# The first 16 heads of the attention, taken into the last 16 tiles of layer one's experts

**Profiler page.** How to read it: one execution, slowest core, us unless ns; L and a number is a source line. 1 busy time by engine, 2 the same in 40 slices (tenths; PEclk the granted TensorE clock), 3 DMA queues, 4 the chain that set the end, 5 groups by cost and what they waited for, 6 DMA issues and landing times.

```text
span 426.3 us, 10086 instructions
## 1 busy us (share of the span) xinstructions
PE 407.9 (96%) x3213; PEld 322.0 (76%) x3213; DVE 331.1 (78%) x1135; ACT 236.5 (55%) x596; POOL 217.2 (51%) x208
## 2 busy tenths in 40 slices
PE   7899999999999999999999989989999999999995
PEld 4756999889999999766666668548777886565684
DVE  5886899989977667768999999974788874544896
ACT  3383243334533344679999972553777776733731
POOL 2114587777834322068886520067776740477720
PEclk9999999999999999959999999999999999999998
DMA  6947688889999999638977979013666653333312
GB/s 223 396 162 264 195 276 254 278 234 285 296 304 290 311 312 306 205 75 238 207 151 176 231 247 288 1 50 99 175 186 184 183 167 101 101 101 110 98 62 74
DMA packets 42275, 84.17 MB, mean 197 GB/s; under 512 B 7137, under 2 KB 27105, under 8 KB 41585
## 3 DMA queue, kind: packets, MB, share of 16 engines
q1 hardware_dynamic: 30656, 60.99, 43.9%
q0 software_dynamic: 9936, 20.85, 19.8%
q10 hardware_dynamic: 1632, 1.71, 1.3%
HBM read 65.81 MB, written 15.60 MB: 191 GB/s over the span
## 4 chain that ended last, share of the span: by engine, by line
PE 76%; DVE 18%; issue 3%; DMA 2%; POOL 1%; ACT 1%; ACTq 0%; DVEq 0%
PE ps L1171 15%; PE ps L1122 7%; PE ps L1187 7%; PE ps L1368 6%; PE ps L1291 5%; PE ps L1149 4%; PE ps L1266 4%; PE ps L966 3%; PE ps L1379 3%; PE ps L1108 3%; PE ps L950 2%; DVE til L1649 2%; DVE til L1655 2%; PE ps L1160 2%; PE ps L1336 2%
## 5 line engine op out<-in xcount | busy, mean ns | idle before, releaser
L546 POOL DMA_INDIRECT til<-xn_rows,gidx x71 | 72.2, 1017 | 87.0 <-PE ps L1160 39.5
L1171 PEld LDWEIGHTS ps<-til,experts 128*128 128x128 f32 x752 | 91.0, 192 | 5.1 <-DVE til L1647 2.2
L1171 PE MATMUL ps<-til,experts 128*128 128x128 f32 x752 | 91.8, 275 | 1.5 <-DVE til L1647 1.4
L710 ACT ACTIVATE til<-ps 128x256 f32<-128x256 f32 x47 | 18.0, 382 | 63.8 <-PE ps L1160 63.8
L837 ACT ACTIVATE til<-til,mxs 128x128 f32<-128x128 f32 (+1 forms) x128 | 49.0, 452 | 0.0
L1187 PE MATMUL ps<-experts,til 128*128 x188 | 48.4, 381 | 0.0
L758 ACT ACTIVATE til<-ps,wtile 128x256 f32<-128x256 f32 x95 | 42.0, 469 | 2.7 <-PE ps L1151 2.4
L1771 DVE CUSTOM_DVE_ANT_0 til<-ps,cst 128x128 f32<-128x128 f32 (+1 forms) x128 | 37.8, 352 | 5.9 <-PE ps L1266 5.1
L1187 PEld LDWEIGHTS ps<-experts,til 128*128 128x128 f32 x188 | 32.1, 190 | 2.8 <-issue 0.3
L1124 PE MATMUL ps<-xn,til 128*64 128x192 f32 x192 | 33.8, 329 | 0.0
L1122 PE MATMUL ps<-experts,til 128*64 x192 | 33.7, 329 | 0.0
(11 more groups left out here) (240 smaller groups left out, 928.3 us busy)
## 6 DMA issues: line engine op xcount, KB each, us to landing
experts<-in_gu SPq DMA_DIRECT2D x47, 512.0 KB, 5.6
sorted_rows<-til SPq DMA_DIRECT2D x95, 128.0 KB, 4.6
experts<-in_gu SPq DMA_DIRECT2D x8, 768.0 KB
experts<-in_dn SPq DMA_DIRECT2D x4, 1024.0 KB, 12.2
experts<-in_dn SPq DMA_DIRECT2D x8, 384.0 KB
experts<-att SPq DMA_DIRECT2D x44, 32.0 KB
til<-xn_rows,gidx POOLq DMA_INDIRECT x71
xr<-in_x SPq DMA_DIRECT2D x2, 512.0 KB, 4.3
```

What stands on the lines that cost most here:

```text
L546: po.indirect_dma_start(to, None, xn_dram[s.n], bass.IndirectOffsetOnAxis(ap=gidx[:, t:t + 1], axis=0))\
L1171: mm = pe.matmul(ps[:, b0, m * P:(m + 1) * P], gw[:, j, k * w + m * P:k * w + (m + 1) * P], xgT[:, j % 2, k, :], start=(k == 0), stop=(k = ...
```

**Old kernel.**

| | before |
|---|---|
| time, median of 3 (us) | 428.1 (427.96 to 428.45) |
| the profiled execution: its time, its span (us) | 428.09, 426.3 |
| mean granted clock of TensorE | 0.985 |
| TensorE busy | 407.9 us, 96% of the span |
| VectorE busy | 331.1 us, 78% |
| ScalarE busy | 236.5 us, 55% |
| GpSimd busy | 217.2 us, 51% |

**Reference program.**

```python
def _L0_attn_ref(x, Wq, Wk, Wv, Wo):
    ...
    q = apply_rope(proj(Wq))
    k = apply_rope(proj(Wk))
    v = proj(Wv)
    scores = jnp.einsum('bhqd,bhkd->bhqk', q, k) / np.sqrt(HEAD_DIM)
    causal = jnp.tril(jnp.ones((t, t), dtype=bool))
    scores = jnp.where(causal[None, None], scores, -jnp.inf)
    attn = jax.nn.softmax(scores, axis=-1)
    out = jnp.einsum('bhqk,bhkd->bhqd', attn, v)
    out = out.transpose(0, 2, 1, 3).reshape(b, t, D_MODEL)
    return jnp.einsum('btd,ed->bte', out, Wo)

def _L0_ffn_ref(hidden_states, router_weight, router_bias, gate_up_proj, gate_up_proj_bias, down_proj, down_proj_bias):
    ...
    gate = jnp.minimum(gate, LIMIT)
    up = jnp.clip(up, -LIMIT, LIMIT)
    glu = gate * jax.nn.sigmoid(gate * ALPHA)
    out = jnp.einsum('etd,edh->eth', (up + 1.0) * glu, down_proj) + down_proj_bias[:, None, :]
    out = out * router_scores.T[:, :, None]
    out = out.sum(axis=0)
    ...

x = L0_attn_x
xn = _layernorm(x, axis=-1)
s = _L0_attn_ref(xn, ...)
g = _silu(_L0_ffn_ref(xn, ...))
x = x + s * g
...
```

**Patch.** The scores, minima and exps of heads 0 to 15 are made in steps 31 to 46 of the tiles, one head a tile on VectorE and ScalarE and two heads in every second tile on TensorE, in PSUM banks 4 and 5. Their probabilities stay in 16 buffers of their own until the attention. The fronts of the later heads (scores, minima, exps) run up to six pairs ahead of their backs, over a ring of 14 buffers. So that ScalarE can take exps between the gates, the gate's sigmoid becomes a tanh: sigmoid(z) = (1 + tanh(z/2)) / 2, with the half put into the tiles' weights and the one into VectorE's multiply. Two loads of ScalarE's function tables written out ahead of their use (`ahead`) fall away.

The diff, with its context cut:

```diff
@@ -168,7 +168,7 @@
         dn_second = [wo0_sb[0:F1, n, :] for n in range(2)] + [xn_free[0:F1, 1536 + n * D:1536 + (n + 1) * D] for n in range(2)]
-        pr = [til[:, 384 * n:384 * (n + 1)] for n in range(6)]
+        pr_more = sb("pr_more", [P, 384])
         prT = [til[:, 384 * n:384 * (n + 1)] for n in range(6, 9)] + [big[:, 14336 + 384 * n:14336 + 384 * (n + 1)] for n in range(5)]
@@ -239,6 +239,11 @@
         shift1 = (rou[:, 2048:3072].rearrange("p (t n) -> p t n", t=4), stk.rearrange("p a w t -> p (a w) t"))
+        xnT0_free = att[:, 6144:8192]
+        pr_ahead = ([rou[:, 2048 + 384 * n:2048 + 384 * (n + 1)] for n in range(4)]
+                    + [stk[:, 1, :, :].rearrange("p w t -> p (w t)")[:, 0:384], pr_more[:, :]]
+                    + [xn_free[:, 384 * n:384 * (n + 1)] for n in range(5)] + [xnT0_free[:, 384 * n:384 * (n + 1)] for n in range(5)])
+        pr_ring = [til[:, 384 * n:384 * (n + 1)] for n in range(6)] + pr_ahead[8:16]
         mxs = sb("mxs", [P, 6, 2])
@@ -396,6 +401,30 @@
         EARLY_ROWS = ((0, 4), (4, 6), (6, 8))
+        AHEAD = 16
+        AHEAD_TILE = 31
+        def probs_of(h):
+            return pr_ahead[h] if h < AHEAD else pr_ring[(h - AHEAD) % len(pr_ring)]
+        def heads_at(t):
+            return (t - AHEAD_TILE,) if t >= AHEAD_TILE else ()
+        def front_first(work):
+            return lambda p, j: work(p, j) if AHEAD // 2 <= p < AHEAD // 2 + 3 else None
+        def front_rest(work):
+            return lambda p, j: work(p, j) if p >= AHEAD // 2 + 3 else None
+        def scores_bank(h):
+            return 4 + h % 2 if h < AHEAD else h % 4
+        assert AHEAD == NT0 - AHEAD_TILE
         ONCE = BATCH * HEADS // 2
@@ -692,7 +721,8 @@
                     top_exp(s)
-                ac.activation(ahead[:, :], ones_e[:, 0:1], (ACT.Sigmoid, ACT.Silu)[s.n])
+                if s.n == 1:
+                    ac.activation(ahead[:, :], ones_e[:, 0:1], ACT.Silu)
                 for i in range(copied, NTT - 1):
@@ -719,7 +749,7 @@
                     ac.wait_ge(s.g_ready, t + 1)
-                    ac.activation(sig[:, j % 2, 0:s.F], gbuf[:, j % 2, :], ACT.Sigmoid, scale=ALPHA)\
+                    ac.activation(sig[:, j % 2, 0:s.F], gbuf[:, j % 2, :], ACT.Tanh, scale=ALPHA / 2)\
                       .then_inc(s.sig_ready, 1)
@@ -759,8 +789,6 @@
                         value_columns(t - 34 if t < 38 else t - (NT0 - 8))
-                    if s.n == 0 and t == NT0 - 3:
-                        ac.activation(ahead[:, :], ones_e[:, 0:1], ACT.Exp)
@@ -793,8 +821,12 @@
+                def probs_ahead(t, j):
+                    for h in heads_at(t):
+                        probs_of_head(h)
                 if s.n == 0:
-                    run_tiles(s, [(0, 1, turn), (0, 1, last_wide), (4, 1, weigh), (1, 1, gate), (1, 1, place_heads), (2, 1, bias_rows)])
+                    run_tiles(s, [(0, 1, turn), (0, 1, last_wide), (4, 1, weigh), (1, 1, gate), (1, 1, place_heads), (2, 1, bias_rows), (2, 1, probs_ahead)])
                 else:
@@ -824,6 +856,13 @@
+            def probs_of_head(h):
+                ac.wait_ge(s_mx, h * 2 + 2)
+                for tt, cols in ((0, slice(0, P)), (1, slice(P, 3 * P))):
+                    ins = ac.activation(probs_of(h)[:, cols], probs_of(h)[:, cols], ACT.Exp,
+                                        bias=mxs[:, h % 6, tt:tt + 1], scale=-1.0)
+                ins.then_inc(s_exp, 1)
             turn_and_project(L[0])
@@ -831,12 +870,7 @@
                 def work(p, j):
-                    h = 2 * p + half
-                    ac.wait_ge(s_mx, h * 2 + 2)
-                    for tt, cols in ((0, slice(0, P)), (1, slice(P, 3 * P))):
-                        ins = ac.activation(pr[h % len(pr)][:, cols], pr[h % len(pr)][:, cols], ACT.Exp,
-                                            bias=mxs[:, h % len(pr), tt:tt + 1], scale=-1.0)
-                    ins.then_inc(s_exp, 1)
+                    probs_of_head(2 * p + half)
                 return work
@@ -863,8 +897,8 @@
-            run_pairs([(13, 8, lambda b, j: gate_tanh(b, j) if b < BATCH - 1 else None), (1, 1, probs(1)), (2, 1, probs_turned_act),
-                       (8, 4, turned0), (0, 1, probs(0)), (4, 2, attended),
+            run_pairs([(13, 8, lambda b, j: gate_tanh(b, j) if b < BATCH - 1 else None), (-5, 1, front_first(probs(1))), (-3, 1, front_rest(probs(1))), (2, 1, probs_turned_act),
+                       (8, 4, turned0), (-6, 1, front_first(probs(0))), (-4, 1, front_rest(probs(0))), (4, 2, attended),
                        (33, ONCE, turned_rows(0, 1)), (34, ONCE, turned_rows(2, 3)), (34, ONCE, lambda n, j: gate_tanh(BATCH - 1, j)),
@@ -1221,11 +1255,16 @@
                 if s.n == 0:
+                    def heads_ahead(t, j):
+                        if t >= AHEAD_TILE and (t - AHEAD_TILE) % 2 == 0:
+                            h = t - AHEAD_TILE
+                            scores_of(h // 4, (h % 4, h % 4 + 1))
                     def first_heads(t, j):
                         if t == NT0 - 1:
-                            scores(0, 0)
-                    run_tiles(s, [(1, 1, up), (0, 1, turn), (0, 4, experts), (0, 1, begin), (1, 1, weights), (1, 1, bias_rows), (3, 1, first_heads), (3, 1, down)])
+                            scores(AHEAD // 4, 0)
+                    run_tiles(s, [(1, 1, up), (0, 1, turn), (0, 4, experts), (0, 1, begin), (1, 1, weights), (1, 1, bias_rows), (3, 1, first_heads), (3, 1, down), (1, 1, heads_ahead)])
                 else:
@@ -1251,19 +1290,26 @@
-                if n == 0:
-                    pe.wait_ge(s_heads[0], 16 * 32)
+                if n == AHEAD // 4:
                     pe.wait_ge(L[0].xgT_ready, NT0)
                     pe.wait_ge(s_heads[1], 16 * 32)
-                if n >= 1:
-                    pe.wait_ge(s_mx, 8 * n)
+                scores_of(n, range(4))
+            def scores_of(n, heads):
+                first = 4 * n + heads[0]
+                if first == 0:
+                    pe.wait_ge(s_heads[0], 16 * 32)
+                    pe.wait_ge(L[0].wexp_out, 2 + BATCH)
+                if first > 0:
+                    pe.wait_ge(s_mx, 2 * first)
                 at = n // 4 % 2 * SEQ
                 for tt, cols in ((0, slice(0, P)), (1, slice(P, 3 * P))):
-                    for r in range(4):
+                    for r in heads:
                         rows = slice(32 * r, 32 * r + DH)
-                        mm = pe.matmul(ps[:, r, cols], heads_qk[n // 8][rows, 0, n % 4, at + tt * P:at + (tt + 1) * P],
+                        mm = pe.matmul(ps[:, scores_bank(4 * n + r), cols], heads_qk[n // 8][rows, 0, n % 4, at + tt * P:at + (tt + 1) * P],
                                        heads_qk[n // 8][rows, 1, n % 4, at:at + (tt + 1) * P], start=True, stop=True)
@@ -1283,12 +1329,14 @@
             def turn_probs(p, j):
+                if p == 0:
+                    pe.wait_ge(s_mx, 2 * AHEAD)
                 for h in (2 * p, 2 * p + 1):
                     for n in range(3):
-                        mm = pe.transpose(ps[:, 4 + h % 2, n * P:(n + 1) * P], pr[h % len(pr)][:, n * P:(n + 1) * P], ident)
+                        mm = pe.transpose(ps[:, 4 + h % 2, n * P:(n + 1) * P], probs_of(h)[:, n * P:(n + 1) * P], ident)
                     mm.then_inc(s_pT, 1)
@@ -1349,7 +1397,7 @@
-            run_pairs([(0, 2, lambda n, j: scores(n, j) if n >= 1 else None), (2, 1, turn_probs), (8, 4, turn_rows),
+            run_pairs([(-6, 2, lambda n, j: scores(n, j) if n == AHEAD // 4 + 1 else None), (-4, 2, lambda n, j: scores(n, j) if n > AHEAD // 4 + 1 else None), (2, 1, turn_probs), (8, 4, turn_rows),
                        (13, 8, project0(0)), (13, 8, project0(1)), (7, 4, turn_back), (4, 2, attend),
@@ -1622,7 +1670,7 @@
                         link(ve.tensor_reduce(wtile[:, 0:NT], ps[:, 7, D:D + 3 * NT].rearrange("p (a t) -> p t a", a=3), AX.X, ALU.add))
-                        ve.tensor_scalar(wtile[:, 0:NT], wtile[:, 0:NT], 1.0 / PARTS, None, ALU.mult).then_inc(s.lists, 1)
+                        ve.tensor_scalar(wtile[:, 0:NT], wtile[:, 0:NT], (0.5 / PARTS, 1.0 / PARTS)[s.n], None, ALU.mult).then_inc(s.lists, 1)
@@ -1652,8 +1700,8 @@
                         ve.wait_ge(s.y_done, t - 1)
-                    ve.tensor_tensor(hT[:, j % 2, :, :], ubuf[:, j % 2, :].rearrange("p (m t) -> p m t", m=2),
-                                     sig[:, j % 2, :].rearrange("p (m t) -> p m t", m=2), ALU.mult).then_inc(s.h_ready, 1)
+                    ve.scalar_tensor_tensor(out=hT[:, j % 2, :, :], in0=sig[:, j % 2, :].rearrange("p (m t) -> p m t", m=2), scalar=1.0,
+                                            in1=ubuf[:, j % 2, :].rearrange("p (m t) -> p m t", m=2), op0=ALU.add, op1=ALU.mult).then_inc(s.h_ready, 1)
@@ -1711,7 +1759,13 @@
-                    run_tiles(s, [(1, 1, bias_columns), (1, 1, gate), (0, 1, weights(s)), (0, 1, bias_weights)])
+                    def heads_ahead(t, j):
```

(27 more changed lines are left out.)

**Effect.** New time over old: 1.0186, so slower.

| | before | changed |
|---|---|---|
| time, median (us) | 428.03 (8 runs) | 436.22 (8 runs, 434.35 to 436.75) |
| ratio to before | 1 | 1.0186, 95% interval 1.0166 to 1.0205 |
| span of the profiled execution (us) | 426.3 | 433.4 |
| mean granted clock of TensorE | 0.985 | 0.992 |

The kernel became 8.2 us slower, where 4.8 us faster was forecast. First the page of the changed kernel: its span, the busy time of the engines, and the chain that ended last (in the kernel before, TensorE had 76% of that chain, GpSimd 1% and DMA 2%).

A forecast was written before the change was run, and what follows sets the result against it. TensorE was taken to bound the tiles, all three engines nearly full in the attention: about 12 us back against 5.6 us longer tiles, 6 us net, capped at 5.3 by the gathers; expected gain 4.8, predicted 423.3 us, range 419.5 to 427.0.

The forecast's parts named there:

- the tiles are bound by TensorE: Layer one's last tiles: TensorE sets the pace, busy 48.00 of 48.00 us at full clock.
- minima and exps of 16 heads find room there: Layer one's last tiles: 9.5 us of VectorE and 12.3 us of ScalarE work go into slack.
- the tanh gate costs nothing: Gate in the tiles: drops a table load off the path; its multiply-add costs VectorE what the multiply did.
- The price of two heads' scores: TensorE in the tiles: estimated 0.7 us a pair, so eight pairs make the tiles 5.6 us longer.
- The 12 us to come back in the attention: Joint and attention: waits, slow clock, scores and stalls give back about 12 us, 6 us net by the engines.
- The clock at the joint: Joint of tiles and attention: TensorE's granted clock is 0.65; some 3 us of slow clock come back.
- the waits: Joint of tiles and attention, where the pipeline of heads fills: some 3 us of TensorE's waits come back.
- The second path: GpSimd's row gathers, back-to-back from the tiles' last store on: they cap the gain, last addition at most 5.3 us earlier.
- lands, I take it, near 243: Last gather before the change: starts at 239.28, assumed to land near 243; with tiles 5.6 us later, near 248.6.
- the cap: Last gathered row's addition, at 253.87 before: can come at most 5.3 us earlier, as its gather lands near 248.6.
- The way to slower that was named: Tiles: pairs cost 1.3 us or more, TensorE waits on VectorE each tile; tiles grow 12 us, 430 us; slower 0.10.
- Running six pairs ahead: Attention: fronts running six pairs ahead of their backs remove 2 to 3 us of stalls.

**Why the prediction was wrong.**

The main cause of the 8.2 us, where a gain of 4.8 was forecast: the gathers of the experts' rows start only after the last tile, the early scores made the tiles 9.5 us longer, and so the last gathers were in flight together with the last weight loads; the last one took 9.97 us to land and held VectorE's last row sum, and everything behind it, until 259.35 us. With nothing changed but those four loads held until after that sum, the time fell from 436.2 to 430.2 us; with the early scores' products almost left out, it fell from 436.2 to 431.8; with both, to 425.0. The kernel before took 428.4 us beside that last one, which lacks some 3.8 us of scores that the kernel before has.

- That the tiles are bound by TensorE, and that minima and exps of 16 heads find room there on VectorE and ScalarE: right. TensorE stays at 48.00 of 48 us, VectorE goes from 32.89 to 35.26, ScalarE from 19.25 to 24.75. With the products nearly left out, and all of that work still there, the tiles became 4.2 us shorter. What VectorE's early work did cost is one wait: after the last tile's gate TensorE waited 1.05 us for the last early minimum.
- That the tanh gate costs nothing: right. Alone it gave 427.8 us beside 428.1.
- The price of two heads' scores, estimated at 0.7 us or 5.6 us in all: mis-sized. It is 1.07 us a pair, 8.6 in all; with the wait of 1.05 us the gathers start 9.45 us later. The estimate lay between half and all of the 0.94 us of four heads, as if part of the cost went by heads. The heads lie in different row groups of the array and run side by side, so two take 0.92 us, and a pair cut to one product of 16 columns a head still made two tiles 0.54 us longer. The Trainium skill, TensorEngine Tiling (Array Packing), under Key Properties, says that such tiles load weights and multiply in parallel; the trace agrees, with 0.92 us for two heads and 0.94 for four. The same section says that a change of tiling mode drains the engine; the trace shows 0.33 us of issue time before the early scores' weight loads and again before the weight loads of the full products behind them, and no run here separates a drain from the rest of it.
- The 12 us to come back in the attention (3 of waits and 3 of slow clock at the joint, 3 to 3.5 of scores, 2 to 3 of stalls): too high. With the loads held, the first gather starts 8.9 us after that of the kernel before (192.67 against 183.76) and the last row sum comes only 1.06 us after it (254.93 against 253.87), so the attention gave back 7.9 us. Even without the collision the change loses, by 2.1 us (430.19 against 428.07; 1.1 in the two profiled executions). The clock at the joint did come back as forecast, from 0.65 to 1.00. What did not come back are the waits: from the last tile's gate and up products to the last row sum TensorE was busy 72.9 of 79.1 us before and 65.1 of 72.1 with the loads held, so it stood idle 6.2 us before and 7.0 after.
- The second path, the gathers that run back-to-back from the last store to the last row sum and cap the gain: that it would set the end was right, and its length too (56.05 us from first to last start, before 55.52). The step that failed for the larger part of the loss is "lands, I take it, near 243", some 4 us after the last issue at 239.28, and with it the cap: 239.28 + 9.45 + 4 would have let the sum come near 253, in time; the sum came at 259.35. I took the landing as fixed, though the weight loads are released by the attention's progress and the gathers by the tiles' end. The change delayed the last gather by 10.0 us (from 239.28 to 249.26), but the first of those four loads by 4.0 us (from 241.93 to 245.91) and the end of their issue by 1.1 us (from 247.01 to 248.13), so the two met. The Trainium skill, DMA: Bandwidth & Descriptors, under Issuing engines are not separate DMA queues, says that transfers of all issuing engines run on the same 16 DMA engines and interleave; the runs agree, with 9.97 us from issue to landing among the loads and under 6.4 us without them.
- What follows the late sum: not foreseen. TensorE waited 3.05 us there, its clock fell to 0.70 in 260 to 270 us (1.00 before), and the output projection's last eight products, 1.81 us on the kernel before's chain, took 3.38. From the sum to the end of the span are 172.4 us before (426.3 - 253.9), 172.5 with the loads held (427.4 - 254.9) and 174.1 in the changed kernel (433.4 - 259.3). So the 6.0 us between these two are 4.4 us of a later sum (259.35 against 254.93) and 1.6 us behind it. Of the 4.4 us VectorE's wait is 3.72; the other 0.7 stood already at 239 us, before the loads, so the meeting itself is some 5.3 us.
- The way to slower that was named, tiles longer by 12 us and gathers ending behind the attention, given 0.10: it came in its outline, not in its causes. A pair cost 1.07 us and not 1.3 or more, and TensorE waited on VectorE once and not in each tile; the tiles grew by 9.5 us. Its 430 us lacked the collision and the clock, and that the kernel with the loads held took 430.2 us is in part luck.
- Running six pairs ahead was given 2 to 3 us. Taken back alone it changed nothing that the spread of the runs lets see, 435.2 against 436.2 us, as the gathers set the end; what it is worth without them was not measured.

**What to carry to other kernels.**

Before work is moved into a stage, look at what waits for that stage's end and not only at the engines' slack in it: here one free engine's list (the gathers) was tied to the last tile, and had room only because it ended early. When two groups of transfers are released by different events, a change that shifts one against the other can make them meet; ask of each late transfer what else is in flight when it lands. And price small products that run side by side by their longest row group, not by their number, and look for a part of the price that stays when the products are made small: here it was half.

**What was not expected of the hardware.**

Scores of two heads in two row groups cost TensorE as much as those of four in four (0.92 and 0.94 us), and cut from two products with 384 columns a head to one with 16 they still made two tiles 0.54 us longer, where the whole pair made them 1.07 us longer. A gather took 9.97 us from issue to landing with four loads of 768 KB just ahead of it, where the median of the gathers whose landing the trace gives is 4.6 us, and under 6.4 us with those loads held back. A wait of 3.05 us on TensorE, which ended at 260.72 us, was followed by a granted clock of 0.70 as a mean of 260 to 270 us, so part of that stretch ran at the lower of its two levels (1.2 and 2.4 GHz); eight products took 3.38 us there, 1.81 in the kernel before.
